# Indices started by ACT, weights first on SP, and the second-layer weights turned later

**Trace summary.** The page is one execution under the profiler, slowest core; times in us unless marked ns, Lnnn a source line. Parts: engine busy times, 40 slices in busy tenths (PEclk is TensorE's granted clock), DMA queues, the critical chain, the costliest instruction groups (busy, mean ns, idle before and its releaser), DMA issues.

```text
span 998.7 us, 15376 instructions
## 1 busy us (share of the span) xinstructions
PE 907.0 (91%) x5070; PEld 757.2 (76%) x5070; DVE 622.9 (62%) x1654; ACT 577.9 (58%) x1291; POOL 410.4 (41%) x434
## 2 busy tenths in 40 slices
PE   4999999999999999999999999999715888899993
PEld 4888888888888888888788888888614666787872
DVE  3345554554554555456877787777504997798986
ACT  3354345335435434533866677666414995798997
POOL 5654363353444435300256666665651001233322
PEclk9999999999999999999999999999957999999997
DMA  6729986787586468461377787886557985898995
GB/s 192 222 64 332 340 264 229 249 268 241 159 252 221 145 223 253 150 207 43 93 171 190 202 195 180 205 181 135 64 79 286 414 337 163 317 364 318 329 335 234
DMA packets 126522, 220.90 MB, mean 221 GB/s; under 512 B 11686, under 2 KB 88968, under 8 KB 126464
## 3 DMA queue, kind: packets, MB, share of 16 engines
q1 hardware_dynamic: 97598, 157.53, 47.6%
q0 software_dynamic: 23488, 38.42, 17.8%
q10 hardware_dynamic: 5378, 24.29, 5.9%
HBM read 130.43 MB, written 89.78 MB: 220 GB/s over the span
## 4 chain that ended last, share of the span: by engine, by line
PE 56%; DMA 22%; POOL 11%; issue 5%; DVE 3%; ACT 2%; SPq 0%; ACTq 0%; POOLq 0%; DVEq 0%
PE bank L828 32%; POOL node_table L433 11%; DMA node_table<-sums,cur 10%; PE bank L836 7%; PE bank L812 6%; PE bank L1177 6%; DMA rest<-in_x 5%; DMA rest<-node_table 5%; PE bank L1188 2%; PE bank L1150 1%; PE bank L1184 1%; DMA units<-in_L_gnn_w_n 1%; DMA first<-in_x 0%; DVE bank L1279 0%; DMA first<-node_table 0%
## 5 line engine op out<-in xcount | busy, mean ns | idle before, releaser
L398 POOL DMA_INDIRECT land<-in_x,cur x196 | 189.6, 967 | 58.9 <-issue 52.1
L433 POOL DMA_INDIRECT node_table<-sums,cur x98 | 162.3, 1656 | 102.9 <-DMA node_table<-sums,cur 61.3
L612 DVE TENSOR_TENSOR x_lo<-bank,x_hi 128x512 fp32r<-128x512 f32 (+1 forms) x150 | 101.7, 679 | 156.9 <-ACT x_hi L450 83.1
L450 ACT ACTIVATE x_hi<-bank 128x512 fp32r<-128x512 f32 (+1 forms) x150 | 87.9, 587 | 151.4 <-PE bank L812 151.4
L828 PE MATMUL bank<-x_hi,w1h_hi 128*128 128x512 f32 (+1 forms) x300 | 124.6, 415 | 0.8 <-DVE x_lo L612 0.8
L828 PE MATMUL bank<-x_hi,w1m_hi 128*128 128x512 f32 (+1 forms) x300 | 123.6, 412 | 0.0
L828 PE MATMUL bank<-x_lo,w1h_hi 128*128 128x512 f32 (+1 forms) x300 | 118.4, 395 | 0.0
L828 PE MATMUL bank<-x_hi,w1h_lo 128*128 128x512 f32 (+1 forms) x300 | 118.3, 394 | 0.0
L828 PE MATMUL bank<-x_hi,w1m_lo 128*128 128x512 f32 (+1 forms) x300 | 116.6, 389 | 0.0
L828 PE MATMUL bank<-x_lo,w1m_hi 128*128 128x512 f32 (+1 forms) x300 | 115.9, 386 | 0.0
L1177 PE MATMUL bank<-work,rest 128*128 128x128 f32 x680 | 87.6, 286 | 8.5 <-DMA rest<-in_x 5.4
(11 more groups left out here) (190 smaller groups left out, 2064.4 us busy)
## 6 DMA issues: line engine op xcount, KB each, us to landing
node_table<-zero SPq DMA_DIRECT2D x25, 1024.0 KB, 11.6
rest<-node_table SPq DMA_DIRECT2D x34, 640.0 KB, 11.6
rest<-in_x SPq DMA_DIRECT2D x32, 640.0 KB, 7.0
out_rows<-rest ACTq DMA_DIRECT2D x30, 640.0 KB
x_turned<-x SPq DMA_DIRECT2D x22, 768.0 KB, 3.2
x<-x_turned SPq DMA_DIRECT2D x22, 768.0 KB, 4.3
land<-in_edge_attr SPq DMA_DIRECT2D x24, 512.0 KB, 5.1
drow<-in_dst SPq DMA_DIRECT2D x48, 256.0 KB, 4.5
```

The lines of the kernel that those rows point to most:

```text
L398: pool.indirect_dma_start(out=land[0:r, slot, kind, t, :], out_offset=None, in_=x, in_offset=bass.IndirectOffsetOnAxis(ap=cur[0:r, slot, k ...
L433: pool.indirect_dma_start(out=table, out_offset=bass.IndirectOffsetOnAxis(ap=cur2[0:r, g % 2, t:t + 1], axis=0), in_=sums[0:r, g % 2, t, : ...
L450: act.activation(x_hl[0][:, k, 0:n], bank[:, TURN + k % 2, 0:n], ACT.Copy).then_inc(hi_ready, 1)
L612: dve.tensor_tensor(x_hl[1][:, k, 0:n], bank[:, TURN + k % 2, 0:n], x_hl[0][:, k, 0:n].bitcast(F32), ALU.subtract).then_inc(lo_ready, 1)
```

**Starting point.**

| what | us |
|---|---|
| time, median of three runs (lowest, highest) | 995.48 (995.46, 996.38) |
| time of the profiled execution | 1000.45 |
| its span on the core | 998.7 |
| PE busy in the span | 907.0 (91%) |
| the four index loads issued on SP, first to last | 1.15 to 4.59 |
| index loads all landed, DVE converts them | 8.36 |
| PE begins to turn weights | 12.13 |
| PE begins to turn the tail group | 19.82 |
| PE busy in 40 to 45 us | 5.00 of 5.00 |
| granted TensorE clock in 15 to 20, 20 to 25, 25 to 30, 30 to 35 us | 1.00, 0.59, 0.72, 1.00 |

**Computes.**

```python
feat = jnp.concatenate([x[dst], x[src], edge_attr], axis=1)            # E x 768
h = silu(feat @ w_full1.T + b_full1) @ w_full2.T + b_full2
score = sigmoid(_bn(h, gamma_int, beta_int))                           # statistics over all edges
m = silu(feat @ w_n1.T + b_n1) @ w_n2.T + b_n2
out = segment_sum(score * m, dst, num_segments=N)
x = _layernorm(x + relu(x + _bn(out, gamma_bn, beta_bn)))
```

**Change tried.** The index loads are issued by ACT instead of SP. SP issues the weight loads first, without waiting for the memset that the index loads need. Each of the two first-layer weights has its own semaphore, so PE starts on one when it has landed. PE turns only the 12 first-layer units before the tail group. Units 12 and 13 (the second layer of h) are turned between the tail's two first-layer passes, units 14 and 15 (second layer of m) after the first full group is turned, in PSUM banks 6 and 7 (`L2`) instead of 4 to 7. ACT and DVE have the matching splits at the same places of their order, and PE waits for the last split before the main body.

```diff
--- before.py
+++ after.py
@@ -222,7 +222,7 @@
 
         c_ident, c_ones, c_mask = sem("c_ident"), sem("c_ones"), sem("c_mask")
         c_zero, c_idx = sem("c_zero"), sem("c_idx")
-        idx_in, w1_in, w2_in, vec_in = sem("idx_in"), sem("w1_in"), sem("w2_in"), sem("vec_in")
+        idx_in, w1_in, w2_in, vec_in = sem("idx_in"), [sem("w1_in0"), sem("w1_in1")], sem("w2_in"), sem("vec_in")
         idx_float, idx_turned, idx_ready = sem("idx_float"), sem("idx_turned"), sem("idx_ready")
         w_turned, w_hi, w_lo = sem("w_turned"), sem("w_hi"), sem("w_lo")
         cur_ready, lane_made = sem("cur_ready"), sem("lane_made")
@@ -251,6 +251,7 @@
         FRONT, BACK = 0, 2
         units_w = [(1, b, k) for b in range(2) for k in range(KC)] + \
                   [(2, b, k) for b in range(2) for k in range(MC)]
+        W1U, W2HU = 2 * KC, 2 * KC + MC
         same_at = [sum(range(b + 1)) * P for b in range(TG)]
 
         def edge_banks(first):
@@ -260,15 +261,12 @@
         def parts_of(g):
             rows = rows_of(g)
             return [(P, slice(0, TG))] if len(rows) == TG else [(r, slice(t, t + 1)) for t, r in enumerate(rows)]
+        def weight_bank(u):
+
+            return TURN + u % 4 if u < W1U else L2 + u % 2
+
 
         def edges_sp(sp, early):
-            sp.wait_ge(c_idx, 1)
-            last = (NT - 1) * P
-            for i, v in enumerate((dst, src)):
-                sp.dma_start(idx_raw[0:NT - 1, i, :], v[0:last].rearrange("(t p) -> t p", p=P)).then_inc(idx_in, 16)
-                sp.dma_start(idx_raw[NT - 1:NT, i, 0:E - last],
-                             v[last:E].rearrange("(o p) -> o p", o=1)).then_inc(idx_in, 16)
-
             def edge_rows(g, slot):
                 if g < G:
                     sp.dma_start(land[:, slot, 2, :, :],
@@ -288,11 +286,12 @@
                              zero[:, :].unsqueeze(1).to_broadcast([P, ZR * MC, P])).then_inc(zeroed, 16)
 
             for b in range(2):
-                sp.dma_start(w1_raw[:, b, :, :], w1[b].rearrange("(c m) k -> m c k", m=P)).then_inc(w1_in, 16)
+                sp.dma_start(w1_raw[:, b, :, :], w1[b].rearrange("(c m) k -> m c k", m=P)).then_inc(w1_in[b], 16)
             for b in range(2):
                 sp.dma_start(w2_raw[:, b, :, :], w2[b].rearrange("(c m) k -> m c k", m=P)).then_inc(w2_in, 16)
 
-            sp.wait_ge(w1_in, 32)
+            for b in range(2):
+                sp.wait_ge(w1_in[b], 16)
             edge_rows(G, 0)
             edge_rows(group(0, 0), 1)
             for b in range(2):
@@ -436,10 +435,20 @@
             pool.wait_ge(added, 64 * G + 16 * len(TAIL))
 
         def edges_act(act):
-            for u, (layer, b, k) in enumerate(units_w):
+            act.wait_ge(c_idx, 1)
+            last = (NT - 1) * P
+            for i, v in enumerate((dst, src)):
+                act.dma_start(idx_raw[0:NT - 1, i, :], v[0:last].rearrange("(t p) -> t p", p=P)).then_inc(idx_in, 16)
+                act.dma_start(idx_raw[NT - 1:NT, i, 0:E - last],
+                              v[last:E].rearrange("(o p) -> o p", o=1)).then_inc(idx_in, 16)
+
+            def weight_high(u):
+                layer, b, k = units_w[u]
                 act.wait_ge(w_turned, u + 1)
                 to = (w1hl if layer == 1 else w2hl)[b][0][:, k, :]
-                act.activation(to, bank[:, TURN + u % 4, 0:F], ACT.Copy).then_inc(w_hi, 1)
+                act.activation(to, bank[:, weight_bank(u), 0:F], ACT.Copy).then_inc(w_hi, 1)
+            for u in range(W1U):
+                weight_high(u)
 
             def round_chunk(p, odd, k, out):
                 n = width(group(p, odd))
@@ -496,8 +505,12 @@
                 round_chunk(-1, 1, k, 0)
             act.wait_ge(vec_in, 16 * 6)
             silu_of_h(-1, 1)
+            for u in range(W1U, W2HU):
+                weight_high(u)
             for k in range(KC):
                 round_chunk(0, 0, k, 0)
+            for u in range(W2HU, len(units_w)):
+                weight_high(u)
             silu_of_m(-1)
             for p in range(NP):
                 if p > 0:
@@ -597,11 +610,14 @@
                 dve.tensor_copy(idx[:, i, 0:NT], bank[:, 0, i * P:i * P + NT]).then_inc(idx_ready, 1)
             dve.tensor_copy(dst_col[:, 0:NT], bank[:, 0, 0:NT]).then_inc(idx_ready, 1)
             dve.memset(earlier[:, :], 0.0).then_inc(idx_ready, 1)
-            for u, (layer, b, k) in enumerate(units_w):
+            def weight_low(u):
+                layer, b, k = units_w[u]
                 dve.wait_ge(w_hi, u + 1)
                 hl = (w1hl if layer == 1 else w2hl)[b]
-                dve.tensor_tensor(hl[1][:, k, :], bank[:, TURN + u % 4, 0:F],
+                dve.tensor_tensor(hl[1][:, k, :], bank[:, weight_bank(u), 0:F],
                                   hl[0][:, k, :].bitcast(F32), ALU.subtract).then_inc(w_lo, 1)
+            for u in range(W1U):
+                weight_low(u)
 
             def rest_chunk(p, odd, k, out):
                 n = width(group(p, odd))
@@ -787,17 +807,22 @@
             for i in range(2):
                 last = pe.transpose(bank[:, 0, i * P:i * P + NT], idx_f[0:NT, i, :], ident[0:NT, 0:NT])
             last.then_inc(idx_turned, 1)
-            pe.wait_ge(w1_in, 32)
-            for u, (layer, b, k) in enumerate(units_w):
-                if u == units_w.index((2, 0, 0)):
+
+            def turn_weight(u):
+                layer, b, k = units_w[u]
+                if layer == 2:
                     pe.wait_ge(w2_in, 32)
+                else:
+                    pe.wait_ge(w1_in[b], 16)
                 if u >= 4:
 
-                    pe.wait_ge(w_lo, u - 3)
+                    pe.wait_ge(w_lo, u - 3 if u < W1U else u - 1)
                 for c in range(MC):
                     part = (w1_raw if layer == 1 else w2_raw)[:, b, c, k * P:(k + 1) * P]
-                    last = pe.transpose(bank[:, TURN + u % 4, c * P:(c + 1) * P], part, ident[:, :])
+                    last = pe.transpose(bank[:, weight_bank(u), c * P:(c + 1) * P], part, ident[:, :])
                 last.then_inc(w_turned, 1)
+            for u in range(W1U):
+                turn_weight(u)
 
             def turn_chunk(i, rows, slot, rows_in, edges_in, k):
                 if k == 0:
@@ -850,17 +875,24 @@
                         pe.wait_ge(taken_h, 2 * i - 1 + c)
                     layer2(c, w2h, g_hl, n).then_inc(l2h_done, 1)
 
-            pe.wait_ge(w_lo, len(units_w))
             for k in range(2):
+                if k == 0:
+
+                    pe.wait_ge(w_lo, W1U)
                 turn_tail(k)
             for k in range(KC):
                 last = l1_h(0, FRONT, k, REST)
                 if k + 2 < KC:
                     turn_tail(k + 2)
             last.then_inc(l1h_front, 1)
+            for u in range(W1U, W2HU):
+                turn_weight(u)
             for k in range(KC):
                 layer1(BACK, w1m, k, REST).then_inc(x_used, 1)
                 turn_even(0, k)
+            for u in range(W2HU, len(units_w)):
+                turn_weight(u)
+            pe.wait_ge(w_lo, len(units_w))
 
             def body(p, slot, turn):
                 final = isinstance(p, int) and p == NP - 1
```

**Predicted.** The prediction took PE as busy without a gap from 40 us, so the opening decides: 3.3 us gained at the tail, 3.2 us given back before the body, 0.1 us faster, 995.2 us, range 992.8 to 997.7.

**Outcome.** New time over old: 1.0099, so slower.

The changed kernel takes 1006.32 us, median of five runs (1005.32 to 1007.02), against 995.61 us for the kernel before in the same comparison (five runs, 995.46 to 996.38). The ratio is 1.0099, with a 95% interval of 1.0083 to 1.0114: slower by 10.7 us where no change was forecast.

The account below looks back on a forecast made before the run.

Parts of the forecast that it names:

- 3.3 us gained: Start of the tail group: PE would begin it near 16.5 us instead of 19.82, 3.3 us earlier.
- 3.2 us given back: Before the body: second-layer splits and PE's wait for the last would move its start from 37.17 to 40.4 us.
- The step that failed: Opening: indices, landed at 8.36 us before, would come 1 us earlier although sharing DMA engines with the weights.
- The tail group waits for gathers: Tail start: the fourth gather, 3.0 us from issue to landing, would release PE at 17.5 us, or 16.5 with earlier indices.
- The other side: Opening: indices landing later among weight traffic would hold PE and gathers; tail gains only 1 us, time 997.6 us.
- The clock: Between 20 and 30 us: an earlier tail may shift slow-clock stretches either way by one or two microseconds.
- What reaches the end: After 40 us PE is busy without a gap, so the opening's saving or loss should reach the end almost whole.

Follow-up runs that it names:

- the opening alone: Kernel before with only index loads issued by ACT and weights first on SP, all 16 weight units still turned before the tail group: ratio 1.0055, 1004.40 us.

**Why the prediction was wrong.**

The change was forecast to end at no difference: 3.3 us gained at the start of the tail group, 3.2 us given back before the body. It ended 10.7 us slower.

**The step that failed: the indices would land about 1 us earlier than 8.36.** They landed 5.7 us later, at 14.10, and this is the main cause of the loss. With the index loads put back on SP ahead of the weights, and all the rest of the change kept, the indices were there at 8.60, the body began at 38.47 instead of 45.49 (37.17 in the kernel before), and the ratio to the kernel before was 1.0008 (0.9983 to 1.0034).

**The mechanism.** The two large index loads have 97 rows of 512 bytes each. Left alone they move at some 21 GB/s and take 7.1% of the sixteen DMA engines, where weight traffic reaches 410 GB/s and takes them all: about one engine of sixteen carries them. When the weights are first, that engine has weight rows to move too. The changed kernel had 56 of its 200 index packets through at 8 us. From 8.4 to 9.4 us all its DMA together made 23 GB/s, about one engine's rate, and moved 16 packets of the weight queue and 15 of the index queue. With each load cut into 96 rows and 1 row, otherwise the same, all 232 packets were through at 8 us, and the indices were ready at 8.29. When the weights were held back and the loads left on ACT in their old shape, they were ready at 8.14. So it is neither ACT's queue nor the shape alone, but the narrow load behind wide traffic. The Trainium skill, in DMA: Bandwidth & Descriptors (section Why a DMA increments its semaphore by 16 and not by 1), says that a transfer is split over the largest number of engines up to 16 that divides its outermost sizes, and gives 96 partitions as 16 engines and 127 as one; 97 is a prime, so it would go on one. The traces agree with that rule: 21 GB/s for the 97 rows alone, and 8.29 us with 96 rows against 14.10 with 97. The Trainium skill, on the same page (section Queues, rings and completion order), says that an engine takes turns between its queues a packet at a time. The trace agrees, with 16 and 15 packets by turns between 8.4 and 9.4 us. The Trainium skill gives such a packet as typically 9 to 17 descriptors; here a turn was a single row, as the slices of 41 and 20 GB/s in that stretch show. Earlier the shares were uneven: the index queue moved 31 packets between 5 and 6 us and 13 in the next two, and why is left open.

**The prediction had the rows that should have warned.** It said that the index loads would now share the DMA engines with the weights, and still put their landing 1 us earlier, with no row behind that 1 us. Nothing in the change starts them sooner: the first is issued at 1.15 in both kernels. In the kernel before the index loads had most of their time without weights (issued from 1.15, first weight load issued at 4.63), and with weights held wholly back they were ready at 8.14, almost the same as 8.36. So 8.36 was the time of the loads nearly by themselves, and the traffic moved ahead of them was all to come.

**The tail group waits for gathers.** The prediction had the gathers, and no longer the weights, release PE for the tail. This step held as a mechanism: in the changed kernel PE waited 3.17 us for them. Its size was wrong, as the gathers follow the indices (first one issued at 16.22 instead of 10.47). Even with the indices on time the landing was under-estimated: the tail began at 19.09 where 16.5 to 17.5 was reckoned, so that the gain there was 0.7 us and not 3.3. The 3.0 us from issue to landing was a median over the 20 gathers of the first 36 us; with the index loads back on SP the tail's fourth gather was issued at 14.79 and PE went on at 19.09, 4.3 us later.

**What the later turning adds.** The prediction reckoned 3.2 us given back: 0.8 us for two splits ahead of the first full group, 0.8 for two more, and a wait of PE before the body. The wait was there, 1.64 us, in every kernel with the later turning. Its net worth depends on the indices. With indices on time the later turning starts the tail 0.7 us earlier and the body 1.3 us later than before, so 2.0 us are given back. With late indices it buys nothing at the front, because the gathers gate the tail: PE began on it at 23.05 with the later turning and at 23.09 without. The body then began at 45.49 with it and at 41.24 without, 4.2 us later (3.7 when the changed kernel was run again, at 44.93). So the 8.3 us are 4.1 for the opening alone (which took 1.0055 of the time before, 1.0034 to 1.0077) and 4.2 for the later turning on top of it, while the turning without the late indices costs 1.3. The 4.2 can be read off the two traces. The first full group is begun 0.3 us later. Its six chunks take 7.6 us instead of 5.9, all of it in the first two, while the granted clock was 0.66 in 35 to 40 us against 1.00 without the later turning. The last weights' turning and PE's wait for their splits take 2.2 us.

**The other side** that the prediction named was the right one in kind: index loads that land later among the weight traffic. It was priced at 997.6 us, a tail gained by only 1 us, where the tail began 3.2 us later than before.

**The clock** was named as a tilt of one or two microseconds either way. It came on the slow side, some 1.7 us in the first full group. The fall followed a wait of PE for gathers: in the changed kernel 2.53 us (1.95 when it was run again), and with the index loads cut into 96 rows and 1 row 2.10 us, the granted clock averaged 0.66 over the stretch of 5 us at its end, between the full 2.4 GHz and half of it. With the opening alone the wait was 1.80 us and the clock stayed at 1.00. That the idle time is the cause is argued from this order of events; no run changed it alone.

**What reaches the end.** That the opening's loss arrives almost whole was right: the first sums of the scatter are taken 8.3 us later (488.5 to 496.8). In all seven traces of this document, whenever the body began (37.17 to 45.49), the first sums came 451.2 to 451.3 us after it. Behind them the traces differ by up to 3.8 us (506.4 to 510.2 to the end) with no order by the opening. The 2.4 us by which the 10.7 exceed the 8.3 no trace places; run again, the changed kernel took 1.0088 (1.0060 to 1.0115) of the time before, 8.8 us.

**What to carry to other kernels.**

Before a small load is put beside or behind a large one, look at how wide it is: a load at a twentieth of the usual rate with a DMA share of nearly nothing runs on few engines, as here on about one, and traffic ahead of it can cost it dearly, however few bytes it has: 5.7 us here. Give such a load a row count that spreads (96 + 1 instead of 97) or let it go first, since here 97 KB of indices release every gather, and 1.5 MB of first-layer weights release only PE. Neither remedy made this kernel faster than the one before (ratios 0.9993 and 1.0008, both within the noise): they take back the loss and leave no gain to be seen. And a reordering that fills a gap is worth what the gap is worth after the other half of the change: test the halves apart, as together they cost 8.3 us of body start and apart 4.1 and 1.3.

**What was not expected of the hardware.**

A load of 0.3 KB held ACT's queue for 6.89 us at issue; it was issued behind two loads of 48.5 KB on the narrow path. With the same loads and no weight traffic ahead the same issue took 2.19 us, on ACT as on SP (2.40 in the run with the loads put back on SP), and with the loads cut into 96 and 1 rows no index load took over 0.53 us to issue. So the issue was slow with what was queued ahead on the narrow path (which limit it meets no run shows), and ACT did nothing else meanwhile: it loaded its function table at 9.54 instead of 0.82 us.

Cutting the loads did not bring the indices earlier than in the kernel before (8.29 against 8.36 us), though it spread them. The index queue moved 112 packets between 4 and 5 us, 2 between 5 and 6, 54 between 6 and 7 and 64 between 7 and 8, so spread loads too went in bursts among the weight rows, and the last of them moved shortly before the last weight load landed (at 9.0).
